# Loads dealt out anew over the attention stage, and an expert tile's result added by two scatters of 64 whole rows

**Trace summary.** How to read it: one execution, slowest core, us unless ns; L and a number is a source line. 1 busy time by engine, 2 the same in 40 slices (tenths; PEclk the granted TensorE clock), 3 DMA queues, 4 the chain that set the end, 5 groups by cost and what they waited for, 6 DMA issues and landing times.

```text
span 1032.1 us, 19339 instructions; the slowest of 8 cores (1016.4 to 1032.1 us)
## 1 busy us (share of the span) xinstructions
PE 828.6 (80%) x5783; PEld 448.0 (43%) x5783; DVE 439.1 (43%) x956; ACT 364.3 (35%) x602; POOL 348.3 (34%) x452
## 2 busy tenths in 40 slices
PE   0895097998989888973998998896999789967696
PEld 0552054565545555641544443442454344433242
DVE  2230255676656746763645425522333232312253
ACT  0243143654545554562422232121222222212165
POOL 5010123222333432252221022224675566634333
PEclk9999599898989987986999999998999999989898
DMA  9999979899887877548656289999888888988786
GB/s 168 156 165 164 128 153 171 142 185 176 167 180 163 194 170 185 173 125 199 150 116 135 66 154 206 288 289 238 125 133 153 153 127 133 128 163 157 171 287 244
DMA packets 85061, 174.96 MB, mean 170 GB/s; under 512 B 13732, under 2 KB 31780, under 8 KB 84708
## 3 DMA queue, kind: packets, MB, share of 16 engines
q0 software_dynamic: 38096, 74.98, 49.3%
q1 hardware_dynamic: 46868, 98.74, 33.0%
HBM read 152.12 MB, written 82.66 MB: 227 GB/s over the span
## 4 chain that ended last, share of the span: by engine, by line
DMA 37%; PE 34%; issue 11%; DVE 7%; POOL 6%; ACT 4%; DVEq 0%; POOLq 0%; SPq 0%; ACTq 0%
DMA x1dram<-yh,toks 19%; PE ps L693 7%; PE ps L1134 5%; DMA SGU<-Su 4%; PE ps L704 4%; DMA band<-scdram 3%; DMA scdram<-sw 3%; PE ps L896 3%; PE ps L716 3%; PE ps L906 3%; DMA ktdram<-kt 3%; ACT sw L1734 2%; DMA WK<-Wk 2%; POOL x1dram L2158 2%; PE ps L815 1%
## 5 line engine op out<-in xcount | busy, mean ns | idle before, releaser
L2158 POOL DMA_INDIRECT x1dram<-yh,toks x78 | 122.5, 1571 | 120.7 <-DMA x1dram<-yh,toks 88.5
L1040 PE MATMUL ps<-wall,xgT 128*128 x624 | 153.1, 390 | 4.1 <-DMA wall<-wgbdram 2.4
L1617 DVE TENSOR_SCALAR yh<-ps,probs 128x512 f32<-128x512 f32 x39 | 29.3, 751 | 166.6 <-DMA x1dram<-yh,toks 160.3
L1040 PE MATMUL ps<-wall,hTt 128*128 x312 | 76.6, 390 | 23.8 <-DVE yh L1617 14.0
L1040 PEld LDWEIGHTS ps<-wall,xgT 128*128 128x128 bf16 x624 | 59.7, 100 | 64.4 <-issue 12.1
L1874 ACT ACTIVATE yh<-ps,probs 128x512 f32<-128x512 f32 x39 | 26.8, 687 | 165.0 <-DMA x1dram<-yh,toks 82.7
L693 PE MATMUL ps<-XT,WQ 128*128 128x448 bf16 (+1 forms) x320 | 68.0, 363 | 20.3 <-DMA WK<-Wk 20.3
L1734 ACT COPY sw<-ps 112x512 f32<-112x512 f32 (+1 forms) x76 | 76.9, 1118 | 16.0 <-PE ps L792 10.8
L704 PE MATMUL ps<-WV,XT 128*128 128x512 bf16 x304 | 77.7, 404 | 3.4 <-ACT kr L1725 3.4
L896 PE MATMUL ps<-XT,SGU 128*128 128x512 bf16 x256 | 65.6, 402 | 15.2 <-DMA SGU<-Su 13.9
L2028 POOL TENSOR_SCALAR ust<-ust 128x1 f32<-128x1 f32 x16 | 4.5, 281 | 216.1 <-DVE ust L1331 216.1
(11 more groups left out here) (232 smaller groups left out, 1464.6 us busy)
## 6 DMA issues: line engine op xcount, KB each, us to landing
scdram<-sw SPq DMA_DIRECT2D x36, 448.0 KB, 9.9
wall<-wgbdram SPq DMA_DIRECT2D x5, 2048.0 KB
xr<-x SPq DMA_DIRECT2D x16, 512.0 KB, 8.5
x1dram<-xr SPq DMA_DIRECT2D x16, 512.0 KB, 7.1
xs<-x1dram SPq DMA_DIRECT2D x16, 512.0 KB, 5.5
out<-xs SPq DMA_DIRECT2D x16, 512.0 KB, 3.7
wide<-awdram SPq DMA_DIRECT2D x18, 448.0 KB, 5.4
wdbdram<-Wd POOLq DMA_DIRECT2D x6, 1024.0 KB, 14.7
```

What stands on the lines that cost most here:

```text
L1040: ins = pe.matmul(out, lhsT, w.bitcast(BF16), start=first, stop=last)
L1617: v.tensor_scalar(yh[2 * (t % 2) + 1][:], dpair[1][:], probs[:, t:t + 1], None, ALU.mult).then_inc(v_y, 1)
L2158: q.indirect_dma_start(out=half_rows, out_offset=bass.IndirectOffsetOnAxis(ap=toks[z][:, t:t + 1], axis=0), in_=yh[2 * (t % 2) + z][:], in ...
```

**Starting point.**

| what | us |
|---|---|
| time, median of 3 runs (lowest, highest) | 1023.49 (1020.66, 1027.7) |
| the profiled execution's own time | 1033.7 |
| its span, slowest core | 1032.1 |
| spans of the 8 cores | 1016.4 to 1032.1 |
| TensorE busy with matmuls | 828.6 (80%) |
| VectorE busy | 439.1 (43%) |
| ScalarE busy | 364.3 (35%) |
| GpSimd busy | 348.3 (34%) |

**Reference program.**

```python
def _L0_attn_ref(x, Wq, Wkv, ...):            # E = 1024, 16 heads of 64, window of 17 keys
    q = _ln(silu(x @ Wq).reshape(B, L, H, D), q_g, q_b)
    kv = silu(x @ Wkv)
    k = _ln(kv[..., :C].reshape(B, L, H, D), k_g, k_b).reshape(B, L, C)
    v = kv[..., C:]
    ...
    attn = softmax(scores - (1.0 - soft_mask) * MASK_PENALTY, axis=-1)
    out = sum(attn[..., w][..., None] * v_pad[:, w:w + L] for w in range(17))
    return silu(out @ Wout)

def _L0_ffn_ref(x, Wr, Wg, Wu, Wd, Sg, Su, Sd, expert_bias):   # 8 experts of 512, top 2
    rw = zeros.at[arange(T)[:, None], top_i].set(softmax(top_v))
    h = silu(x @ Wg[e]) * (x @ Wu[e])
    out = einsum(rw, h @ Wd[e])
    return out + silu(x @ Sg) * (x @ Su) @ Sd

x = _layernorm(x + _L0_attn_ref(x, ...))
x = _layernorm(x + _L0_ffn_ref(x, ...))
```

**Patch.**

1. Attention stage. The zeroing of `aw_dram` and of the padding rows of `x1_dram` now waits for the last part of Wq and Wk. Parts 2, 3 and 4 of xT are loaded in steps 4, 8 and 12 and not at the start; Wout is loaded in two halves in steps 5 and 6; Wv is loaded in packets of up to 4 KB. The casts of expert weights into DRAM run in steps 7 to 16 (gate and up) and 20 to 23 (down). Wq and Wk lie in one tile, a pair of each as Sg and Su lie, so that Sg and Su are loaded over it part by part in steps 17 to 20. Shared products begin at step 20. The key statistics go to DRAM as one run of 512 bytes a partition (keys are dealt to the four matmuls with a stride of 4).
2. Expert stage. A tile's result is added by two scatters of 64 whole rows (4 KB a row) each, not by two of 128 half rows (2 KB). Both wait for both halves of the result and for both scatters of the tile before. Sd is cast into a DRAM copy in step 24 and loaded by SyncE's queue; the shared hidden rows lie in DRAM as they are loaded.

```diff
-FILL = {21: (0, 0, 1, 1, 0), 22: (1, 1, 0, 1, 1), 23: (1, 1, 0, 1, 1),
-        24: (1, 1, 0, 1, 1), 25: (1, 1, 1, 1, 1), 26: (1, 1, 1, 1, 1)}
+FILL = {20: (0, 0, 1, 1, 0), 21: (0, 1, 1, 1, 0), 22: (1, 0, 1, 1, 0),
+        23: (1, 1, 0, 1, 1), 24: (1, 1, 0, 1, 1), 25: (1, 1, 0, 1, 1),
+        26: (1, 1, 0, 1, 1)}
+def pair_at(c, z):
+    return 8192 * (c // 4) + 4096 * z + 1024 * (c % 4)
...
+            sp.wait_ge(m_wqk[3], 32)
             for j in range(3):
                 sp.dma_start(out=aw_dram[j], in_=wide[0][:]).then_inc(m_zero, 16)
...
                     sp.dma_start(out=bass.AP(kt_dram[u].tensor, 0,
-                                             [[32, 116], [116 * 32, nj], [1, 32]]),
-                                 in_=view(kt[u % 2], 0, [[32, nj], [1, 32]], 116)
-                                 ).then_inc(m_kt[u % 2], 16)
+                                             [[128, 116], [1, 128]]),
+                                 in_=kt[u % 2][0:116, :]).then_inc(m_kt[u % 2], 16)
...
             load_xT(1)
-            q.dma_start(out=WV[:], in_=Wv_h).then_inc(m_wv, 16)
-            load_xT(2)
-            q.dma_start(out=WO[:], in_=Wout_h).then_inc(m_wo, 16)
-            load_xT(3)
-            load_xT(4)
+            q.dma_start(out=WV[:], in_=Wv_h, max_dma_last_dim=ROWB).then_inc(m_wv, 16)
...
-                if 3 <= s < 13:
-                    precast(s - 3)
-                elif 13 <= s < 19:
-                    precast_down(s - 13)
+                if s in (4, 8, 12):
+                    load_xT(s // 4 + 1)
+                if s in (5, 6):
+                    load_wo(s - 5)
+                if 7 <= s < 17:
+                    precast(s - 7)
+                if 17 <= s < 21:
+                    q.wait_ge(p_P, P_USE[("k", 2 * s - 1)] + 1)
+                    load_w(SGU, Sg_h, 0, s - 17)
+                    load_w(SGU, Su_h, 1, s - 17)
+                for n in {20: (0,), 21: (1, 2), 22: (3, 4), 23: (5,)}.get(s, ()):
+                    precast_down(n)
+                if s == 24:
+                    precast_shared(0)
+                    precast_shared(1)
...
-                if s == 20:
-                    q.wait_ge(p_P, P_USE[("k", 39)] + 1)
-                    for j in range(2):
-                        load_shared(0, j)
-                        load_shared(1, j)
-                if 21 <= s < 23:
-                    load_shared(0, s - 19)
-                    load_shared(1, s - 19)
...
-                for z in range(2):
-                    if z == 0:
-                        q.wait_ge(a_y, t + 1)
-                    else:
-                        q.wait_ge(v_y, t + 1)
-                    if t:
-                        q.wait_ge(m_ya[z], 16 * t)
+                q.wait_ge(a_y, t + 1)
+                q.wait_ge(v_y, t + 1)
+                if t:
+                    q.wait_ge(m_ya, 32 * t)
+                else:
+                    q.wait_ge(m_tb, 16)
+                for z, idx in enumerate((toks, toksb)):
                     q.indirect_dma_start(
-                        out=half_rows,
-                        out_offset=bass.IndirectOffsetOnAxis(
-                            ap=toks[z][:, t:t + 1], axis=0),
-                        in_=yh[2 * (t % 2) + z][:], in_offset=None,
-                        compute_op=ALU.add).then_inc(m_ya[z], 16)
+                        out=x1_dram,
+                        out_offset=bass.IndirectOffsetOnAxis(ap=idx[0:64, t:t + 1],
+                                                             axis=0),
+                        in_=yr[t % 2][64 * z:64 * z + 64, :], in_offset=None,
+                        compute_op=ALU.add).then_inc(m_ya, 16)
...
             for t in range(ET):
-                if t in (18, 20, 22, 24):
-                    if t == 18:
-                        q.wait_ge(p_dn, 16)
-                    load_shared_down((t - 18) // 2)
                 if t + 3 < ET:
```

More of the change, by code:

```diff
@@ L86, in unit_krows @@
 def unit_krows(u):
-    return [(j, 116) for j in range(4)] if u < 4 else [(0, 116), (1, 116), (2, 40)]
+    return [(j, 116 if u < 4 else 68) for j in range(4)]
 def fill_steps(s, place):
@@ L173, in build_program @@
     wgb_dram = nc.dram_tensor("wgbdram", [5, 128, 8192], BF16, kind="Internal").ap()
+    sdb_dram = nc.dram_tensor("sdbdram", [128, 8192], BF16, kind="Internal").ap()
     wdb_dram = nc.dram_tensor("wdbdram", [6, 128, 4096], BF16,
@@ L265, in build_program @@
         WO = sb("WO", [128, 8192], BF16, sa)
-        WQ = sb("WQ", [128, 8192], BF16, sa)
-        WK = sb("WK", [128, 8192], BF16, sa)
+        WQK = sb("WQK", [128, 16384], BF16, sa)
         sa.close()
@@ L316, in build_program @@
         toki = sb("toki", [128, ET], U32, se)
-        toks = [sb(f"toks{z}", [128, ET], U32, se) for z in range(2)]
+        toks = sb("toks", [128, ET], U32, se)
+        toksb = sb("toksb", [64, ET], U32, se)
         probs = sb("probs", [128, ET], F32, se)
@@ L324, in build_program @@
         hb = sb("hb", [128, 512], BF16, se)
-        yh = [sb(f"yh{j}", [128, 512], F32, se) for j in range(4)]
+        yr = [sb(f"yr{j}", [128, 1024], F32, se) for j in range(2)]
         pad_to(46912, se)
@@ L391, in build_program @@
         m_xg = [sem(f"m_xg{j}") for j in range(3)]
-        m_ya = [sem(f"m_yadd{z}") for z in range(2)]
+        m_ya, m_tb = sem("m_yadd"), sem("m_tokshi")
         m_sd = sem("m_sd")
@@ L481, in prog_sync @@
             sp.wait_ge(v_const, 1)
+            sp.dma_start(out=rc[:], in_=rc_h).then_inc(m_rc, 16)
+            sp.dma_start(out=ub[:], in_=ub_h).then_inc(m_rc, 16)
+            sp.wait_ge(m_wqk[3], 32)
             for j in range(3):
@@ L485, in prog_sync @@
                          in_=wide[0][:].bitcast(F32)).then_inc(m_zero, 16)
-            sp.dma_start(out=rc[:], in_=rc_h).then_inc(m_rc, 16)
-            sp.dma_start(out=ub[:], in_=ub_h).then_inc(m_rc, 16)
             def load_x(m):
@@ L500, in store_hidden @@
                 sp.wait_ge(v_shh, k + 1)
-                sp.dma_start(out=bass.AP(hs_dram.tensor, TOK * f + 512 * tb,
+                sp.dma_start(out=bass.AP(hs_dram.tensor, 4096 * tb + 512 * f,
                                          [[8 * TOK, 128], [1, 512]]),
@@ L538, in prog_sync @@
                     sp.wait_ge(g_kt, u + 1)
-                    nj = 4 if u < 4 else 3
                     sp.dma_start(out=bass.AP(kt_dram[u].tensor, 0,
-                                             [[32, 116], [116 * 32, nj], [1, 32]]),
-                                 in_=view(kt[u % 2], 0, [[32, nj], [1, 32]], 116)
-                                 ).then_inc(m_kt[u % 2], 16)
+                                             [[128, 116], [1, 128]]),
+                                 in_=kt[u % 2][0:116, :]).then_inc(m_kt[u % 2], 16)
                 if i4 is not None:
@@ L589, in prog_sync @@
             sp.wait_ge(m_pre, 16 * 10)
-            sp.wait_ge(m_pred, 16 * 6)
+            sp.wait_ge(m_pred, 16 * 8)
             def load_gate_up(e):
@@ L612, in prog_sync @@
             store_hidden(29)
-            sp.wait_ge(p_rank, 3)
+            sp.wait_ge(v_tab, 3)
+            sp.dma_start(out=toksb[:], in_=toks[64:128, :]).then_inc(m_tb, 16)
             load_down(5)
@@ L623, in prog_sync @@
             load_gate_up(6)
-            sp.wait_ge(v_tab, 3)
             sp.wait_ge(v_route, 1)
@@ L629, in prog_sync @@
             load_down(7)
+            sp.wait_ge(p_dn, 16)
+            for z in range(4):
+                sp.wait_ge(p_gu, 18 + 2 * z)
+                sp.dma_start(out=SD[:, 2048 * z:2048 * z + 2048],
+                             in_=sdb_dram[:, 2048 * z:2048 * z + 2048]
+                             ).then_inc(m_sd, 16)
             def load_hidden(tb):
-                sp.dma_start(out=view(hs, 512 * tb, [[TOK, 8], [1, 512]]),
-                             in_=bass.AP(hs_dram.tensor, 512 * tb,
-                                         [[8 * TOK, 128], [TOK, 8], [1, 512]])
+                sp.dma_start(out=hs[:, 4096 * tb:4096 * tb + 4096],
+                             in_=hs_dram[:, 4096 * tb:4096 * tb + 4096],
+                             max_dma_last_dim=ROWB
                              ).then_inc(m_hl[tb], 16)
@@ L649, in prog_sync @@
             sp.wait_ge(p_dn, ET)
-            for z in range(2):
-                sp.wait_ge(m_ya[z], 16 * ET)
+            sp.wait_ge(m_ya, 32 * ET)
             for m in range(6):
@@ L684, in proj @@
                 use = P_USE[(kind, n)]
-                W = WQ if kind == "q" else WK
+                at = pair_at(c, 0 if kind == "q" else 1)
                 col, w = (UT * u + 8, UQ[u]) if kind == "q" else (UT * u, UK[u])
@@ L693, in proj @@
                     ins = pe.matmul(pP[use % 2][:, 0:w],
-                                    W[:, 1024 * c + 128 * k:1024 * c + 128 * k + 128],
+                                    WQK[:, at + 128 * k:at + 128 * k + 128],
                                     xt(k, col, w), start=k == 0, stop=k == 7)
```

(80 more changed lines are left out.)

**Effect.** Change in run time: +2.7%.

| | before | after |
|---|---|---|
| time, median (us) | 1023.62 | 1051.49 |
| ratio, 95% interval | | 1.0266 (1.0221 to 1.0311) |
| the profiled execution's own time | 1033.7 | 1050.42 |
| span of the slowest core | 1032.1 | 1048.7 |
| mean of the 8 cores' spans | 1023.6 | 1037.3 |

The change made the kernel slower by 2.7%. For the last three of the four experiments further down the time given is that of the profiled execution, their fastest: of their others, 1087.8 and 1098.94 us with half rows and the joint wait, and 1059.92 us with one scatter, had a die at a lower granted clock (0.79 to 0.88) and are left aside, while 1066.04 us with half rows and the joint wait, and 1016.29 us with the joint wait gone, had none.

A forecast was written before the change was run, and what follows sets the result against it. It took three stretches of the attention stage as bound by DMAs and the expert stage partly by the scatters. Savings of 6 + 20 - 3 + 18 + 7 = 48 us led from 1023.5 to 975 us, between 945 and 1003.

The forecast's parts named there:

- Expert stage: Adding scatters: shorter issue and later second start with joint landing nearly cancel; Sd off GpSimd's queue helps; 7 us saved.
- The prediction's way to the slower side: Expert stage: scatters issue as long as now, one after another, 1.6 us more a tile, 62 us, 1037 us; chance 0.04.
- Start: Start of the attention stage: moving 2 MB of zeroing behind the first weights gives back about 6 us.
- Step 4 of the attention loop: Attention stage, 82 to 122 us: later Wout and xT loads and longer store runs save 20 of 30.6 idle us.
- Loads moved into steps 5 to 12: Attention stage: the loads moved return here, where casts move out in exchange; 3 us charged.
- Steps 20 to 24: Late attention stage: shared weights loaded three steps earlier, with room on the DMA engines (share 0.62); 18 us saved.
- The attention stage as a whole: The attention terms together: 6 at the start, 20 in step 4, 3 charged, 18 in steps 20 to 24.

The follow-up runs named there:

- the last three of the four experiments: The changed kernel with half rows, joint wait kept: 1054.83 us; with whole rows, joint wait gone: 997.78 us; with one scatter of 128 whole rows: 1035.28 us.

**Why the prediction was wrong.**

The prediction was 975 us (945 to 1003), faster by about 48 us; measured were 1051.5 us, 2.7% slower. The main cause of the outcome is the joint wait: each of a tile's two adding scatters now waits for both of the tile before. Where the second scatter was sent to a tensor of its own and each waited only for its own, with rows and bytes as in the changed kernel, the stretch from the first scatter to the last fell from 325.4 to 265.9 us and the profiled execution took 997.8 us. With half rows put back and the joint wait kept, the stretch was 334.9 us and the execution took 1054.8; with half rows and a wait for each half, on the same chip, they were 272.8 and 1001.0.

- **Expert stage: 7 us saved was predicted, 44.8 us were lost (280.6 to 325.4). This is the step that failed.** It said that a shorter issue, and on the other side the later start of the second scatter and the wait for both, would "nearly cancel". The issue hardly became shorter: 1.57 us for 128 half rows, 1.42 for 64 whole ones, 12 us in all over the 78 scatters. The wait for both, named there and priced at about as much, cost 59.5 us, 1.57 a tile. Before, each half was a chain of its own, and one flew while the other was waited for and issued: in the kernel before, GpSimd issued a scatter at 766.56 us while that of 762.98 landed only at 768.73. With one chain the DMA engines' share falls from 0.87 to 0.65 and a tile takes about 8.5 us, not 7.3. The waits of 88.5 us on GpSimd were counted as a cost; they were the waits of two chains that covered one another. The small saving itself came: with the old scatters kept, the rest of the change made the stretch 7.8 us shorter, and whole rows in place of half ones, each waiting for its own, made it another 6.9: -7.8 - 6.9 + 59.5 = +44.8. These two small terms compare single executions.
- **The prediction's way to the slower side was nearly this one.** It had the scatters issued one behind the other in full, 1.6 us more a tile, 62 us in all, and 1037 us. The price a tile is what the joint wait measured, 1.57 to 1.63 us. In the trace the second issue does lie in the chain, 1.70 us behind the first. But that is not the whole account: with a single scatter of 128 whole rows the stretch was still 307.2 us, since its landing took longer (median 6.6 us, against 5.6 of the second of two), so without the second issue 18 of the 59.5 us came back. This way was given 0.04 and should have had far more, since the diff states the joint wait.
- **Start: 6 us predicted, 5.8 measured.** The chain's first piece, the wait for the first parts of Wq and Wk, went from 24.37 to 18.59 us. Right in size; that it was the zeroing, moved behind these weights, was not tried alone.
- **Step 4 of the attention loop: 20 us predicted, about 28 measured.** The waits for the store of the key statistics and for the scores' band, said to stand behind loads of Wv, Wout and xT, went from 21.5 and 15.7 us to 3.6 and 2.4; the band came in at 119.4 us before and 85.8 after, 33.6 earlier, of which 5.8 came from the start. (These times, and the leads in the next points, compare core 0 before with core 3 after, the slowest of each.) The trace agrees with the mechanism, small transfers held up by weights that were not needed yet: the DMA share from 82 to 122 us fell from 1.03 to 0.72. How much is due to the store's longer runs of 512 bytes, and how much to the loads, was not tried apart.
- **Loads moved into steps 5 to 12: 3 us charged, about 8 measured.** The lead over the kernel before, 33.6 us at the band, had shrunk to 25.3 at the third store of key statistics (285.97 us before, 260.71 after). In between, the chain after the change has 11.1 and 7.6 us of waiting for the second store of key statistics and its band.
- **Steps 20 to 24: 18 us predicted, about 9 measured.** The saving was to come from the shared weights Sg and Su, loaded three steps earlier. The waits for them are gone from the chain. But the casts of the down weights went into the room that they left (issued from 422.9 to 504.3 us, before the change from 294.1 to 403.1; those of Sd came only at 525.5): the DMA share from 470 to 550 us rose from 0.62 to 0.83, and the chain now waits 14.0 and 18.1 us for two stores of scores. The lead, 25.3 us at the third store of key statistics, was 28.6 us at the last store of key statistics (463.44 and 434.82) and 37.2 us at the routing tables (642.1 and 604.9). Then 17.1 us of waiting for a store of shared rows came, and at the first scatter (681.6 and 650.3) the lead was 31.3. That it is the casts which delay those stores is read from the trace, whose stores wait while the casts run, and was not tried alone.
- **The attention stage as a whole** was predicted at 41 us and gave 33.3 (mean of the cores, first scatter at 674.9 and 641.6). With the scatters put back to what they were, the kernel took 1001.5 us, 0.968 (0.9632 to 0.9728) of the kernel before on the same chip. So this part of the forecast held in sign and roughly in size, and the scatters took back more than all of it.

The Trainium skill's page "DMA: Bandwidth & Descriptors", section "Anatomy of one DMA — SWDGE (gpsimd) path", gives a DMA a fixed part of about 2.0 us beside one that goes by bytes. The trace agrees that a scatter of half the bytes isn't half as long (5.3 to 6.7 us with another in flight, against 6.5 to 9.4 here), though both are well above what the page's figures give, 2.6 and 3.2 us by estimate for 256 and 512 KB.

The same page of the Trainium skill, section "Rules for kernel authors", says that a write to bytes which an accumulating DMA has read and not yet written back is lost, so the earlier DMA's semaphore has to be waited for. No run here shows such a loss.

**What to carry to other kernels.**

Where updates of the same memory must be ordered, split them by address, so that each part needs to wait only for its own predecessor: two halves of every row make two chains that cover each other's waiting and issuing, two halves of the rows (whose targets can cross) make one chain. Whole rows in place of half rows are worth little beside that: 7 to 9.5 us here, against 59.5 to 62 for the second chain. The fastest kernel here that adds every row keeps the new loads and the two chains by half rows: 1001.5 us, where the kernel before took 1032.0 on the same chip. Before counting a wait as loss, look whether something else was in flight during it. If so, merging the two waits can take that overlap away, as it did here.

**What the runs showed of the hardware.**

- An indirect scatter's issue on GpSimd hardly depends on its size: 1.40 to 1.43 us for 64 rows of 4 KB, 1.57 for 128 rows of 2 KB, 1.58 for 128 rows of 4 KB.
- For an adding scatter, the time from issue to landing grows much less than its bytes, 5.3 to 6.7 us with 256 KB (beside another of the same size, issued 1.7 us earlier) and 6.5 to 9.4 with 512 KB in the pieces shown, 5.6 and 6.6 as medians of the 8 cores. One chain added a tile's 512 KB every 8.1 us uncut and every 8.5 (whole rows) or 8.8 (half rows) cut in two; two chains added it every 6.9 us (whole rows: 265.9 less 2.6 for the last second issue, over 38) to 7.3 (the kernel before).
- The store of the key statistics (58 KB) and the load of the scores' band (119 KB) took 21.5 and 15.7 us of the chain with a DMA share of 1.03 from 82 to 122 us, and 3.6 and 2.4 us with a share of 0.72, the store then in longer runs.
